# Expert stages of eight: the pairs' weighted outputs summed by TensorE in PSUM instead of added by VectorE

## The chip, the cores and the metric

The kernel runs on one core of a Trainium2 chip, in one launch. The metric is device time in microseconds (us) of that core, from the start of the program to its end. A profiled execution adds a trace of every instruction on TensorE (PE, its weight loads apart as PEld), VectorE (DVE), ScalarE (ACT), GpSimd (POOL) and the queue engine SyncE (SP), and the clock that TensorE was granted.

## What is computed

A small vision network of four layers runs on an input of 2 x 16 x 16 tokens with 64 channels, all in float32. Each layer has a mixing part (a selective state scan over four directions; neighbourhood attention; a content-dependent 3 x 3 filter; a plain channel projection) and then a mixture of experts with a residual. The change concerns the experts. For the first three layers the experts' part reduces to this, with `E = 8` experts, hidden size 256, and a weight per token and expert that is zero for all experts but the one or two chosen:

```python
out = jnp.zeros_like(xf)
for e in range(E):
    h = act(xf @ W1[e] + b1[e])                 # gelu, gelu, relu
    out = out + w_dense[:, e:e + 1] * (h @ W2[e] + b2[e])
t = t + out
```

The fourth layer has 16 experts with a gated hidden layer of 128 and no bias; it keeps its way of summing.

## The kernel before

**Staging.** The program is one chain: each part normalises the tokens, turns them so that channels lie on partitions, and computes on all 512 tokens at once. Each engine has its own stream of instructions in the order written, and waits on semaphores. There are no loops over data blocks beyond the experts: the first 180 us are the scan, then come the expert stage f=0, the attention, expert stage f=1, the filter, f=2, the projection and f=3, one after the other.

**An expert stage of eight (f = 0, 1, 2).** Experts are handled in pairs, p = 0 to 3; the two experts of a pair lie on the two halves of the 128 partitions. For each pair:

- `hidden(p)` on TensorE (L836, L837) makes the hidden layer in PSUM banks 1 to 4, and ScalarE applies the activation (L541) into a ring of eight tiles in SBUF.
- `down(p)` on TensorE (L856) multiplies it back to 64 channels per expert, into PSUM bank 5 or 6 by turns (5 + p % 2). It ends with `y_ready`.
- `weights(p)` on TensorE (L875) spreads the pair's router weights over the partitions, into bank 7; ScalarE copies them to the SBUF tile `wb[:, p]` (L555), which ends with `wb_sb`. For p = 0 it first turns the weights (L864), and waits until VectorE has copied them (L1255).
- `combine(f, p)` on VectorE (L1264) adds the bias to the bank and multiplies by the weights. The result goes to `acc` for p = 0, else to one of two tiles `tmp`; it ends with `comb`. For p = 1 and 2 VectorE then adds `tmp` to `acc` (L1268); the last of these additions ends with `acc_ready`.

At the end TensorE sums the two halves of the partitions and turns the result back to tokens on partitions, with the constant `stack_i` as the moving operand: four matmuls on `acc` after `acc_ready` (L909), four on the last pair's `tmp` after its `comb` (L913), all accumulated in bank 0. VectorE adds that to the residual (L1189; in f=2 after five instructions that replace non-finite values, from L1282), and the next normalisation begins.

**Order around the change.** The order on TensorE is written out by hand: `hidden(0)`, `hidden(1)`, `down(0)`, `hidden(2)`, `down(1)`, `weights(0)`, `hidden(3)`, `weights(1)`, `down(2)`, `weights(2)`, the first half of `down(3)`, `weights(3)`, the second half of `down(3)`, then L909 and L913. After L913 TensorE runs idle matmuls that keep its clock up (L628, 17 of them, 23 after f=2) until the normalised tokens arrive to be turned (L637). `down(p)` for p = 2 and 3 waits for the `comb` of pair p - 2, whose bank it overwrites.

A float32 matmul of the program shows in the trace as two rows for its passes, each with a weight load of its own: the four matmuls of L909 are eight rows.

Of the kernel before, what the change touches and what calls it, by code (L numbers as in the profile page):

```python
# [34 lines left out]
P = 128  # L35
BATCH, SIDE, CH = 2, 16, 64
TOKENS = BATCH * SIDE * SIDE
TB = TOKENS // P
# [44 lines left out]
def build(nc, d, out):  # L83

    ctx = ExitStack()
    with ctx:
# [9 lines left out]
        def bank(i):  # L96
            return ps[:, i, :]
# [24 lines left out]
        ident, anti, stack_i = k32("ident"), k32("anti"), k32("stack_i")  # L122
# [86 lines left out]
        wb = view(4096, 4096).rearrange("p (q l) -> p q l", q=8)  # L209
        acc = view(8192, 512)  # L210
        tmp = view(8704, 1024).rearrange("p (r l) -> p r l", r=2)
# [55 lines left out]
        hid_ps, hid_ready, y_ready, wb_ps, wb_sb, comb = (sem(n) for n in ("hid_ps", "hid_ready", "y_ready", "wb_ps", "wb_sb", "comb"))  # L267
        acc_ready, out_ps, gate_ready = sem("acc_ready"), sem("out_ps"), sem("gate_ready")
# [355 lines left out]
        def _(pe):  # L624
# [29 lines left out]
            for k in range(DIRS):  # L654
                last = pe.matmul(bank(5)[:, k * P:(k + 1) * P], w_xdt[:, k], w_dt[:, k], start=True, stop=True)
# [9 lines left out]
            for s in range(TAPS):  # L665
                dy, dx = divmod(s, 3)
                last = pe.matmul(bank(3), w_conv[:, s], xp[:, :, dy:dy + SIDE, dx:dx + SIDE],
                                 start=(s == 0), stop=(s == TAPS - 1))
# [140 lines left out]
            for t in range(TB):  # L809
                last = pe.matmul(bank(1)[:, t * CH:(t + 1) * CH], gated[:, t * P:(t + 1) * P], w_out[:], start=True, stop=True)  # L810
# [3 lines left out]
            def experts(f):  # L814
                n, e_n = LN_OF_FFN[f], E_OF[f]
                pairs = e_n // 2
                base, base_w = 16 * f, 4 * f
                got(f"wr_{f}", f"w2_{f}", f"w1_{f}")
                turn(n)
                turned(n)  # L820
                for t in range(TB):
                    last = pe.matmul(bank(7)[:, t * e_n:(t + 1) * e_n], xt[:, t * P:(t + 1) * P], wr[f][:], start=True, stop=True)  # L822
                last.then_inc(logits, 1)
                if f == 0:
                    pe.wait_ge(w1_scaled, 1)
                per = 16 // pairs

                def hidden(p):

                    for q in range(0, per, 2 if f < 3 else 1):  # L830
                        j = per * p + q
                        if f < 3:
                            if j >= 4:
                                pe.wait_ge(hid_ready, base + j - 2)
                            blk = 4 * p + q // 2
                            pe.matmul(bank(1 + j % 4), w1_block(f, blk), xt[0:CH], start=True, stop=True).then_inc(hid_ps, 1)  # L836
                            pe.matmul(bank(2 + j % 4), w1_block(f, blk + 2), xt[CH:P], start=True, stop=True).then_inc(hid_ps, 1)  # L837
                        else:
                            if j > 2:
                                pe.wait_ge(hid_ready, base + j - 1)  # L840
                            pe.matmul(bank(gate_bank(j)), w1_block(f, j), xt[0:CH], start=True, stop=True)  # L841
                            pe.matmul(bank(gate_bank(j) + 1), w1_block(f, 16 + j), xt[CH:P], start=True, stop=True)\  # L842
                              .then_inc(hid_ps, 1)

                def down(p, between=False):

                    if p >= 2:
                        pe.wait_ge(comb, base_w + p - 1)
                    for q in range(per):
                        if between and q == per // 2:  # L850
                            weights(p)
                        j = per * p + q
                        blk = 4 * p + 2 * (q % 2) + q // 2 if f < 3 else j
                        pe.wait_ge(hid_ready, base + j + 1)
                        o = CH * (q % 2)
                        last = pe.matmul(ps[o:o + CH, 5 + p % 2, :], w2[f][:, blk], hid[:, j % RING],  # L856
                                         start=(q < 2), stop=(q >= per - 2), skip_group_check=True)
                    last.then_inc(y_ready, 1)

                def weights_turn():  # L860

                    pe.wait_ge(w_ready, f + 1)
                    for t in range(TB):
                        last = pe.transpose(bank(7).bitcast(BF16)[0:PARTS * e_n, t * P:(t + 1) * P],  # L864
                                            wp[:, t, 0:PARTS * e_n], ident16)
                    last.then_inc(wt_ps, 1)

                def weights(p):

                    if p == 0:  # L870
                        weights_turn()
                        pe.wait_ge(wt_sb, f + 1)
                    else:
                        pe.wait_ge(wb_sb, base_w + p)
                    pe.matmul(bank(7), spread_w[e_n][0:PARTS * e_n, p], wt[0:PARTS * e_n, :], start=True, stop=True).then_inc(wb_ps, 1)  # L875

                hidden(0)
                if f == 2:
                    pe.wait_ge(oh_ready, 1)
                    for t in range(TB):  # L880
                        for t2 in range(t + 1):
                            last = pe.matmul(bank(0)[:, t * 8:t * 8 + 8], tri16 if t2 == t else ones16,
                                             oh16[:, t2 * 8:t2 * 8 + 8], start=(t2 == 0), stop=(t2 == t))
                    last.then_inc(count_ps, 1)
                if f < 3:
                    hidden(1)
                    down(0)
                    hidden(2)
                    down(1)
                    weights(0)  # L890
                    hidden(3)
                    weights(1)
                    down(2)
                    weights(2)
                    down(3, between=True)
                else:
                    for p in range(1, pairs):
                        hidden(p)
                        if p >= 2:
                            down(p - 2)  # L900
                            weights(p - 2)
                    for p in range(pairs - 2, pairs):
                        down(p, between=(p == pairs - 1))
                        if p < pairs - 1:
                            weights(p)

                pe.wait_ge(acc_ready, f + 1)
                for t in range(TB):
                    pe.matmul(bank(0)[:, t * CH:(t + 1) * CH], acc[:, t * P:(t + 1) * P], stack_i,  # L909
                              start=(t == 0), stop=False, skip_group_check=True)  # L910
                pe.wait_ge(comb, base_w + pairs)
                for t in range(TB):
                    last = pe.matmul(bank(0)[:, t * CH:(t + 1) * CH], tmp[:, (pairs - 1) % 2, t * P:(t + 1) * P], stack_i,  # L913
                                     start=False, stop=(t == TB - 1), skip_group_check=True)
                last.then_inc(out_ps, 1)
# [9 lines left out]
            for t in range(TB):  # L925
                for kb in range(2):
                    k0 = (t // 2) * SEQ + KEY_ROW0[t % 2] * SIDE + kb * KEY_HALF
                    last = pe.matmul(bank(5)[0:KEY_HALF, (2 * t + kb) * CH:(2 * t + kb + 1) * CH],
                                     xt[:, k0:k0 + KEY_HALF], w_v[:], start=True, stop=True)
# [54 lines left out]
            for a in range(2):  # L984
                pe.wait_ge(at_sb[a], 1)
                for t in range(TB):
                    last = pe.matmul(bank(1)[:, t * CH:(t + 1) * CH], at[:, a, t * P:(t + 1) * P], w_pr[:, a],
                                     start=(a == 0 and t == 0), stop=(a == 1 and t == TB - 1), skip_group_check=True)
# [35 lines left out]
        def _(dve):  # L1024
# [232 lines left out]
            def combine(f, p):  # L1257

                base_w, pairs = 4 * f, E_OF[f] // 2
                dve.wait_ge(wb_sb, base_w + p + 1)  # L1260
                dve.wait_ge(y_ready, base_w + p + 1)
                o = acc if p == 0 else tmp[:, p % 2]
                b2 = col(f"b2_{f}", p) if f < 3 else 0.0
                dve.scalar_tensor_tensor(out=o, in0=bank(5 + p % 2), scalar=b2, in1=wb[:, p],  # L1264
                                         op0=ALU.add, op1=ALU.mult).then_inc(comb, 1)
                if 0 < p < pairs - 1:
                    dve.wait_ge(comb, base_w + p + 1)
                    last = dve.tensor_tensor(acc, acc, tmp[:, p % 2], ALU.add)  # L1268
                    if p == pairs - 2:
                        last.then_inc(acc_ready, 1)  # L1270
                    else:
                        link(last)
# [279 lines left out]
```

## Time and profile before

| | |
|---|---|
| median of two runs | 379.62 us (377.01 and 382.23) |
| the profiled execution, its own time | 382.15 us |
| its span, first to last instruction | 380.3 us |
| mean granted TensorE clock, share of full speed | 0.856 |
| busy: PE, DVE, ACT, POOL | 294.0, 248.8, 147.0, 129.2 us |
| the chain that ended last, by engine | PE 44%, DVE 18%, POOL 9%, issue 7%, ACT 2% |

The busy share is an average over parts with different limits. VectorE carries most of the scan in the first half; TensorE most of the second half, where the expert stages lie. The chain of work that ended last is followed back from the last instruction, at each step to what released it; a line that stands in it with its duration lies on the path that sets the end. Lines of before (L856, L1264) and of after differ from line 876 on: L909 and L913 become L923 and L927, L1264 and L1268 become L1278 and L1282, L1189 becomes L1203.

### The profile page before, as it was taken

To read this page: it belongs to the slowest core of one execution; us is meant where nothing else is said; L and a number is where in the kernel's file an instruction comes from. 1 tells how busy PE (TensorE), PEld (TensorE's weight loads), DVE (VectorE), ACT (ScalarE), POOL (GpSimd) and SP (SyncE) were. 2 spreads that over 40 slices of the span, in tenths; PEclk is the share of its full clock that TensorE was granted. 3 is DMA by queue.
4 is the path that set the end of the run, shared out by engine and by line. 5 is a ranking of instruction groups with operands and counts; after the bars stand their busy time and mean duration, and the time that the engine had idled before them with its cause. 6 is when DMAs were issued, how large, how long until landed. Compare 5 with 4: busy or idle time off the path is not lost.

```text
span 380.3 us, 4365 instructions
## 1 busy us (share of the span) xinstructions
PE 294.0 (77%) x1574; PEld 129.4 (34%) x1582; DVE 248.8 (65%) x471; ACT 147.0 (39%) x285; POOL 129.2 (34%) x78
## 2 busy tenths in 40 slices
PE   6996452535375676968689989998999999987996
PEld 3332010100011113411343468986324642443332
DVE  2227699969999999898741666533334451657585
ACT  1157333322153352235046357632563036503452
POOL 3000155498579798657900105221001010020000
PEclk9698558656688688569969999999799999999999
DMA  7950000000000000000400000000000000000000
GB/s 259 354 229 0 2 0 1 0 0 2 0 1 0 3 0 2 0 2 2 164 0 2 0 0 3 3 0 2 0 0 3 0 0 2 0 0 2 2 0 14
DMA packets 4983, 9.97 MB, mean 26 GB/s; under 512 B 2673, under 2 KB 3249, under 8 KB 4706
## 3 DMA queue, kind: packets, MB, share of 16 engines
q1 hardware_dynamic: 4962, 9.70, 7.3%
q8 instruction: 12, 0.20, 0.2%
q14 instruction: 9, 0.07, 0.1%
HBM read 9.57 MB, written 0.13 MB: 26 GB/s over the span
## 4 chain that ended last, share of the span: by engine, by line
PE 44%; DVE 18%; POOL 9%; issue 7%; ACT 2%; DVEq 0%; POOLq 0%
DVE arena L1164 8%; PE ps L856 8%; PE ps L836 6%; POOL arena L421 5%; PE ps L628 4%; PE ps L967 4%; PE ps L841 3%; DVE arena L1154 2%; PE ps L955 2%; POOL bias L438 2%; PE ps L875 2%; PE ps L713 1%; PE ps L941 1%; PE ps L822 1%; PE ps L738 1%
## 5 line engine op out<-in xcount | busy, mean ns | idle before, releaser
L421 POOL TENSOR_TENSOR arena<-arena 128x1024 f32<-128x1024 f32 x31 | 74.2, 2399 | 51.6 <-DVE arena L1164 51.5
L738 PE MATMUL ps<-arena,c 32*128 32x512 bf16 (+1 forms) x384 | 41.5, 522 | 61.5 <-DVE arena L1154 51.2
L1164 DVE TENSOR_TENSOR_SCAN arena<-ps,arena 128x1024 f32<-128x1024 f32 x32 | 72.9, 2279 | 0.1
L523 ACT ACTIVATE ps<-ps,aneg 128x510 f32<-128x510 f32 x64 | 39.6, 656 | 84.3 <-PE ps L738 84.3
L397 POOL TENSOR_TENSOR rstd<-ve,mhalf 128x4 f32<-128x4 f32 (+1 forms) x8 | 8.7, 1088 | 113.7 <-DVE ve L1059 113.0
L1154 DVE TENSOR_TENSOR arena<-ps,arena 128x1024 f32<-128x1024 f32 x32 | 38.5, 1204 | 8.3 <-PE ps L738 4.8
L738 PEld LDWEIGHTS ps<-arena,c 32*128 32x128 bf16 x384 | 9.2, 107 | 102.3 <-DVE arena L1154 69.9
L628 PE MATMUL ps<-idle 128*128 128x512 bf16 x147 | 35.7, 395 | 2.0 <-POOL idle L400 1.3
L780 PE MATMUL ps<-arena,c 128*32 128x512 f32 x128 | 26.2, 848 | 0.9 <-POOL arena L421 0.8
L856 PE MATMUL ps<-arena 128*64 128x512 f32 x96 | 25.6, 611 | 0.1
L466 ACT ACTIVATE xt<-ps 64x256 f32<-64x256 f32 (+1 forms) x8 | 3.0, 381 | 58.1 <-PE ps L637 58.1
L541 ACT ACTIVATE arena<-ps,cols 128x512 f32<-128x512 f32 x32 | 20.1, 686 | 11.8 <-PE ps L837 11.7
L628 PEld LDWEIGHTS ps<-idle 128*128 128x128 bf16 x155 | 15.4, 103 | 20.8 <-issue 4.9
L836 PE MATMUL ps<-xt,arena 64*128 64x512 f32 x32 | 18.9, 720 | 0.3 <-ACT arena L541 0.2
L837 PE MATMUL ps<-xt,arena 64*128 64x512 f32 x32 | 18.9, 719 | 0.0
L841 PE MATMUL ps<-xt,arena 64*128 64x512 f32 x32 | 17.3, 664 | 2.0 <-DVE arena L1381 2.0
L455 POOL TENSOR_TENSOR arena<-arena,rrec 128x704 f32<-128x704 f32 x8 | 10.9, 1359 | 23.1 <-DVE rrec L1314 23.1
L555 ACT ACTIVATE arena<-ps 128x512 f32<-128x512 f32 x20 | 11.9, 598 | 14.8 <-PE ps L875 14.8
L842 PE MATMUL ps<-xt,arena 64*128 64x512 f32 x32 | 17.5, 672 | 0.0
L1264 DVE SCALAR_TENSOR_TENSOR arena<-ps,cols,arena 128x512 f32<-128x512 f32 x12 | 9.0, 751 | 10.8 <-ACT arena L555 10.1
L1255 DVE COPY arena<-ps 24x512 bf16<-24x512 bf16 (+1 forms) x4 | 1.7, 413 | 21.6 <-PE ps L864 21.6
L1065 DVE TENSOR_SCALAR xn<-x,mv,rstd 128x64 f32<-128x64 f32 (+1 forms) x32 | 10.1, 457 | 8.0 <-POOL rstd L397 8.0
(215 smaller groups left out, 516.7 us busy)
## 6 DMA issues: line engine op xcount, KB each, us to landing
arena<-in_w SPq DMA_DIRECT2D x5, 512.0 KB, 5.9
bias<-in_rpb SPq DMA_DIRECT2D x1, 1408.0 KB, 9.8
w<-in_w SPq DMA_DIRECT2D x2, 512.0 KB, 7.6
arena<-in_w SPq DMA_DIRECT2D x1, 1024.0 KB, 10.6
c<-in_c SPq DMA_DIRECT2D x1, 740.0 KB, 5.6
c<-in_c SPq DMA_DIRECT2D x1, 608.0 KB, 6.4
arena<-in_w_conv SPq DMA_DIRECT2D x1, 576.0 KB, 4.5
w_bc<-in_w_bc SPq DMA_DIRECT2D x1, 512.0 KB, 5.4
```

Source lines behind the costliest of these rows:

```text
L421: pool.tensor_tensor(hc[:, i % HC_SLOTS], states[i % 4], c_all, ALU.mult).then_inc(hc_done, 1)
L523: act.activation(a, a, ACT.Exp, scale=aneg[:, q:q + 1]).then_inc(exp_done, 1)
L541: act.activation(hid[:, j % RING], bank(1 + j % 4), func, bias=b1).then_inc(hid_ready, 1)
L628: pe.matmul(bank(into), idle[:, 0:P], idle[:], start=True, stop=True)
L738: done.append(pe.matmul(dst, spread[rows_, m], src, start=(part == 0), stop=(part == PARTS - 1)))
L780: last = pe.matmul(ps[32 * g:32 * g + 32, 6, :], state_sum[:, m], hc[:, i % HC_SLOTS, s], start=False, stop=(q == PAIRS // 2 - 1), skip_gr ...
L836: pe.matmul(bank(1 + j % 4), w1_block(f, blk), xt[0:CH], start=True, stop=True).then_inc(hid_ps, 1)
L837: pe.matmul(bank(2 + j % 4), w1_block(f, blk + 2), xt[CH:P], start=True, stop=True).then_inc(hid_ps, 1)
L841: pe.matmul(bank(gate_bank(j)), w1_block(f, j), xt[0:CH], start=True, stop=True)
L856: last = pe.matmul(ps[o:o + CH, 5 + p % 2, :], w2[f][:, blk], hid[:, j % RING], start=(q < 2), stop=(q >= per - 2), skip_group_check=True)
L1154: dve.tensor_tensor(states[i % 4], ps[:, 4:6, :], b_all, ALU.mult).then_inc(mul_done, 1)
L1164: dve.tensor_tensor_scan(h, decay_banks(i).rearrange("p s l -> p (s l)"), h, 0.0, ALU.mult, ALU.add).then_inc(scan_done, 1)
```

## The change

For f = 0, 1 and 2 `combine` writes each pair's weighted output over the weights that it has just used, `wb[:, p]`, instead of `acc` and `tmp`, and VectorE's two additions are left out. A new function `out_sum(p)` on TensorE does for each pair what L909 did for the sum of three pairs: four matmuls on `wb[:, p]`, accumulated in bank 0, after that pair's `comb`. The calls for pairs 0 and 1 stand between `weights(2)` and the first half of `down(3)`, those for pairs 2 and 3 at the end. `down(3)` no longer waits for `comb` itself, as `out_sum(1)` ahead of it does. Stage f=3 stays as it was; since it is now the only one that raises `acc_ready`, it waits for 1 instead of 4.

```diff
@@ down @@
-                    if p >= 2:
+                    if p >= 2 and (f == 3 or p == 2):
                         pe.wait_ge(comb, base_w + p - 1)
@@ after weights @@
+                def out_sum(p):
+
+                    pe.wait_ge(comb, base_w + p + 1)
+                    for t in range(TB):
+                        last = pe.matmul(bank(0)[:, t * CH:(t + 1) * CH], wb[:, p, t * P:(t + 1) * P], stack_i,
+                                         start=(p == 0 and t == 0), stop=(p == pairs - 1 and t == TB - 1), skip_group_check=True)
+                    if p == pairs - 1:
+                        last.then_inc(out_ps, 1)
@@ the order of f < 3 @@
                     weights(2)
+                    out_sum(0)
+                    out_sum(1)
                     down(3, between=True)
+                    out_sum(2)
+                    out_sum(3)
+                    return
...
-                pe.wait_ge(acc_ready, f + 1)
+                pe.wait_ge(acc_ready, 1)
@@ combine @@
-                o = acc if p == 0 else tmp[:, p % 2]
+                o = wb[:, p] if f < 3 else acc if p == 0 else tmp[:, p % 2]
                 b2 = col(f"b2_{f}", p) if f < 3 else 0.0
                 dve.scalar_tensor_tensor(out=o, in0=bank(5 + p % 2), scalar=b2, in1=wb[:, p],
                                          op0=ALU.add, op1=ALU.mult).then_inc(comb, 1)
-                if 0 < p < pairs - 1:
+                if f == 3 and 0 < p < pairs - 1:
```

On TensorE, at the end of stage f=0, this stands in a row before, from `weights(2)` on (with the semaphores that an instruction waits for):

```order
L875 MATMUL ps<-arena,c 128x512 [waits wb_sb]
L856 MATMUL ps<-arena,w_0 64x512 [waits hid_ready,comb]
L856 MATMUL ps<-arena,w_0 64x512 [waits hid_ready]
L875 MATMUL ps<-arena,c 128x512 [waits wb_sb]
L856 MATMUL ps<-arena,w_0 64x512 [waits hid_ready] x2
L909 MATMUL ps<-c,arena 128x64 [waits acc_ready]
L909 MATMUL ps<-c,arena 128x64 x3
L913 MATMUL ps<-c,arena 128x64 [waits comb]
L913 MATMUL ps<-c,arena 128x64 x3
L628 MATMUL ps<-idle 128x512 [waits l_w_pr,l_w_v,l_w_qk]
```

And this after, at the same place:

```order
L875 MATMUL ps<-arena,c 128x512 [waits wb_sb]
L881 MATMUL ps<-c,arena 128x64 [waits comb]
L881 MATMUL ps<-c,arena 128x64 x3
L881 MATMUL ps<-c,arena 128x64 [waits comb]
L881 MATMUL ps<-c,arena 128x64 x3
L856 MATMUL ps<-arena,w_0 64x512 [waits hid_ready] x2
L875 MATMUL ps<-arena,c 128x512 [waits wb_sb]
L856 MATMUL ps<-arena,w_0 64x512 [waits hid_ready] x2
L881 MATMUL ps<-c,arena 128x64 [waits comb]
L881 MATMUL ps<-c,arena 128x64 x3
L881 MATMUL ps<-c,arena 128x64 [waits comb]
L881 MATMUL ps<-c,arena 128x64 x3
```

Eight matmuls of 64 columns now stand ahead of the two halves of `down(3)`, and the eight at the end stay eight: 16 in place of 8 in the stage. The same holds for f=1 and f=2.

On VectorE, the same stage before, from the copy of the turned weights to the residual:

```order
L1255 COPY arena<-ps 24x512 [waits wt_ps]
L1264 SCALAR_TENSOR_TENSOR arena<-ps,cols,arena 128x512 [waits y_ready,wb_sb] x2
L1268 TENSOR_TENSOR arena<-arena 128x512 [waits comb]
L1264 SCALAR_TENSOR_TENSOR arena<-ps,cols,arena 128x512 [waits y_ready,wb_sb,dve_step]
L1268 TENSOR_TENSOR arena<-arena 128x512 [waits comb]
L1264 SCALAR_TENSOR_TENSOR arena<-ps,cols,arena 128x512 [waits y_ready,wb_sb]
L1189 TENSOR_TENSOR x<-x,ps 128x256 [waits out_ps]
```

And after:

```order
L1269 COPY arena<-ps 24x512 [waits wt_ps]
L1278 SCALAR_TENSOR_TENSOR arena<-ps,cols,arena 128x512 [waits y_ready,wb_sb] x4
L1203 TENSOR_TENSOR x<-x,ps 128x256 [waits out_ps]
L1061 BN_STATS stats<-x 128x6 [waits resid]
L1061 BN_STATS stats<-x 128x6 x3
```

The two additions between the four multiplications are gone, and with them the wait of the third for the first addition (`dve_step`).

## Rows read from the trace of the kernel before

**Rows 1.** The page: span, and busy us with share and instructions.
```profile
span 380.3 us, 4365 instructions
PE 294.0 (77%) x1574; PEld 129.4 (34%) x1582; DVE 248.8 (65%) x471; ACT 147.0 (39%) x285; POOL 129.2 (34%) x78
```

**Rows 2.** The chain, end of f=0: start us, us, engine, line, how many.
```profile
210.48 0.32 PE ps L875
210.80 1.01 PE ps L856 x4
211.81 0.32 PE ps L875
212.13 1.01 PE ps L856 x4
213.13 1.04 PE ps L909 x8
214.17 0.99 PE ps L913 x8
215.16 0.05 issue
215.22 3.62 PE ps L628 x16
```

**Rows 3.** The chain, the same two pieces of f=1 and f=2.
```profile
285.92 1.04 PE ps L909 x8
286.96 0.99 PE ps L913 x8
...
328.36 1.04 PE ps L909 x8
329.40 1.01 PE ps L913 x8
```

**Rows 4.** VectorE's timeline, end of f=0: start, us, operation, [idle before <- releaser].
```profile
207.05 0.75 DVE L1264 SCALAR_TENSOR_TENSOR arena<-ps,cols,arena 128x512 f32<-128x512 f32 x1 [1.11 <-ACT arena L555]
209.28 0.75 DVE L1264 SCALAR_TENSOR_TENSOR arena<-ps,cols,arena 128x512 f32<-128x512 f32 x1 [1.49 <-ACT arena L555]
210.07 0.69 DVE L1268 TENSOR_TENSOR arena<-arena 128x512 f32<-128x512 f32 x1
211.52 0.75 DVE L1264 SCALAR_TENSOR_TENSOR arena<-ps,cols,arena 128x512 f32<-128x512 f32 x1 [0.76 <-ACT arena L555]
212.31 0.69 DVE L1268 TENSOR_TENSOR arena<-arena 128x512 f32<-128x512 f32 x1
213.25 0.75 DVE L1264 SCALAR_TENSOR_TENSOR arena<-ps,cols,arena 128x512 f32<-128x512 f32 x1 [0.25 <-PE ps L856]
215.20 0.42 DVE L1189 TENSOR_TENSOR x<-x,ps 128x256 f32<-128x256 f32 x1 [1.20 <-PE ps L913]
```

**Rows 5.** TensorE's timeline at the same place.
```profile
212.06 1.08 PE L856 MATMUL ps<-arena,w 128*64 128x512 f32 x4
213.06 1.10 PE L909 MATMUL ps<-c,arena 128*128 128x64 f32 x8
214.06 1.10 PE L913 MATMUL ps<-c,arena 128*128 128x64 f32 x8
```

**Rows 6.** ScalarE's timeline there: weight copies for pairs 2 and 3.
```profile
210.84 0.60 ACT L555 ACTIVATE arena<-ps 128x512 f32<-128x512 f32 x1 [0.43 <-PE ps L875]
212.16 0.60 ACT L555 ACTIVATE arena<-ps 128x512 f32<-128x512 f32 x1 [0.73 <-PE ps L875]
212.78 1.28 ACT L569 ACT_TABLE_LOAD   x1
```

**Rows 7.** Stretches: us, each engine's busy us (instructions), PEclk, DMA share, GB/s.
```profile
210.00:215.00 5.00, 5.00 (x30) 2.49 (x27) 2.92 (x5) 2.88 (x4) 0.00 (x0) 1.00 0.00 0
265.00:270.00 5.00, 5.00 (x15) 2.19 (x15) 2.28 (x12) 1.93 (x4) 0.00 (x0) 0.50 0.01 3
270.00:275.00 5.00, 5.00 (x20) 1.48 (x18) 1.47 (x9) 3.23 (x7) 0.00 (x0) 0.84 0.00 0
350.00:355.00 5.00, 4.91 (x16) 1.62 (x16) 2.17 (x11) 1.19 (x2) 0.00 (x0) 0.66 0.00 0
```

**Rows 8.** TensorE's timeline: `hidden` in f=1 at half and at full clock.
```profile
268.25 1.06 PE L836 MATMUL ps<-xt,arena 64*128 64x512 f32 x1
269.10 1.07 PE L836 MATMUL ps<-xt,arena 64*128 64x512 f32 x1
...
274.63 0.59 PE L836 MATMUL ps<-xt,arena 64*128 64x512 f32 x1
275.06 0.59 PE L836 MATMUL ps<-xt,arena 64*128 64x512 f32 x1
```

**Rows 9.** TensorE's timeline ahead of f=1: the attention's projection, then idle matmuls.
```profile
257.31 2.00 PE L987 MATMUL ps<-w_pr,arena 128*128 128x64 f32 x16
259.37 2.75 PE L628 MATMUL ps<-idle 128*128 128x512 bf16 x12
```

**Rows 10.** The line L909: weight loads and matmuls, duration ns min/median/max.
```profile
L909 PEld LDWEIGHTS ps<-c,arena x32: 186/192/192, 213.1 to 376.2; 128*128 128x128 f32 x32
L909 PE MATMUL ps<-c,arena x32: 275/275/323, 213.1 to 376.3; 128*128 128x64 f32 x32
```

## Prediction

> **What bounds the kernel now.** I read the page first: VectorE is busy 248.8 us and TensorE 294.0 of 380.3 [rows 1], so the shares alone would let one believe that work moved off VectorE is a gain. They are averages over the whole program. The change touches only the ends of three expert stages, so I went to the chain of work that ended last, at the end of f=0. From `weights(2)` to the residual it is TensorE's alone, piece after piece: `weights(2)`, four rows of `down(3)`, `weights(3)`, four rows more, L909 and L913, each beginning where the last ended, 4.7 us in all [rows 2]. Over the stretch of 210 to 215 us TensorE is busy for 5.00 of 5.00 us and VectorE for 2.92 [rows 7]. The stretch is bound by TensorE. The same two closing pieces stand in the chain of f=1 and f=2 with the same durations [rows 3], so what holds for f=0 holds three times.
>
> Then VectorE's own timeline there: its waits. Each L1264 was released by ScalarE's weight copy or by TensorE, after 0.25 to 1.49 us of idling, and never by the addition ahead of it [rows 4].
>
> **What is removed.** Six additions, 0.69 us each, two in each stage: 4.1 us of VectorE's time. I cost them at nothing. The first ends at 210.76, and the L1264 behind it waits until 211.52 for the copied weights. The second runs from 212.31 to 213.00 [rows 4], while TensorE does the second half of `down(3)`, from 212.06 until L909 starts at 213.06 [rows 5]. That cover is nearly used up: the addition ends 0.06 us before the instruction that needs it. If it had been a little later it would have been on the path, and its removal a gain; as it is the gain lies between nothing and 0.06 us a stage, as L909 begins 1.00 us after the four rows of L856 do, and the four rows of the first half before `weights(3)` also take 1.01 in the chain [rows 2, 5]. So L909 was not held up.
>
> **What is added.** Each stage had eight matmuls on `stack_i`, and now has 16. Eight program matmuls are 16 rows. Eight rows of this form take 1.04 us in L909 and 0.99 in L913 in the chain [rows 2, 3], and the two groups start 1.00 us apart [rows 5]. So `out_sum(0)` and `out_sum(1)` cost 2 x 1.0 = 2.0 us a stage. The operand is another tile of the same shape and the clock is full there [rows 7], so I take the row's own price.
>
> Can they fill a wait? TensorE has none after `weights(2)` [rows 2]. They stand ahead of `down(3)`, in program order, and all that is behind them moves back by 2.0 us: `down(3)`, `weights(3)`, the weight copy, the last `comb`. `out_sum(0)` and `out_sum(1)` wait for the `comb` of pairs 0 and 1, which end at 207.80 and 210.03 [rows 4]; TensorE comes to them at about 210.7 and 211.7, so neither wait holds anything. `down(3)` loses a wait that was over already (the same 210.03 against its start at 210.73, that is 210.80 by the chain).
>
> **The tail.** `out_sum(2)` takes the place of L909 and needs the `comb` of pair 2, over at 212.27 [rows 4], some 2.8 us before TensorE gets there. `out_sum(3)` takes the place of L913: the last L1264 began 0.19 us after `down(3)` had ended and took 0.75 [rows 4, 5], that is 0.94, and the 1.0 us of `out_sum(2)` covers it as L909 did. Nothing is gained or lost. The residual, at 215.20 before, should come at 217.2.
>
> **What follows.** ScalarE's copy for pair 3, 212.16 before, comes 2.0 us later, and the table load behind it [rows 6] too; nothing needs that table before the tokens are turned: it was loaded at 214.06 and the turning began behind the idle matmuls, at 218.84 [rows 2], so 4.8 us of cover, and both ends shift alike. The 17 idle matmuls start when `out_sum(3)` is through, as they started behind L913, and the normalisation starts at the same moment: both shift together. VectorE writing over its own input `wb[:, p]` I cost at nothing: L1268 writes over its input `acc` too and takes 0.69, less than the 0.75 of L1264, which writes elsewhere [rows 4]; by these two rows the bound is from -0.06 to 0.06 us on the four, and only the last lies anywhere near the path. Stage f=3 has the same instructions.
>
> **Sum.** 3 x 2.0 = +6.0 us. Bounds: if a weight load could hide fully, a row would cost no less than its columns: 512 columns take 0.43 us at full clock [rows 8], 64 then 0.053, 16 rows 0.86 us, three stages +2.6. On the other side the longest reading is 1.04 for each group, +6.2, and with a change of kind of matmul at each edge of the inserted group (`weights(3)`, one bf16 row of 512 columns, takes 0.32 between the halves of `down(3)`, and such a row among its like in L628 takes 3.62 / 16 = 0.23 [rows 2]: 0.1 for the change) +0.1 a stage: +6.5.
>
> The Trainium skill, page "TensorE: Matmul & The Clock Gate", section "Back-to-back issue gap", gives a gap of N / 2.4 + 2.5 ns at full clock, for N moving columns; for 64 columns that is an estimate of 29 ns a row, 0.47 us for 16 rows and +1.4 in all. The same page's section "LDWEIGHTS (loading the stationary operand)" prices a weight load by the stationary columns, P / 1.2 ns, 107 ns for 128. The trace agrees with the second: the loads of L909 last 192 ns, overlapped [rows 10], and eight rows take 1.0 us, 125 ns for one. By the first the change would be within 0.4%, by the second 1.6% slower.
>
> Against its own execution, 382.15 us, the sum gives 388.2. That execution is 2.5 us above the median shown, 379.62; of the three times known two are at 382.2 and one at 377.0, and nothing says which a new run will take. I start from the mean of the three, 380.5, and forecast **386.5 us**.
>
> **Rivals.**
>
> *The clock falls in a new place: slower by more.* In f=1 TensorE was granted 0.50, that is 1.2 of 2.4 GHz, from 265 to 270, and 0.84 over the next 5 us [rows 7], and the matmuls of `hidden` came 0.85 us apart instead of 0.43 [rows 8]. At a share c the work of 5 us would take 5c at full clock, so this cost 2.5 + 0.8 = 3.3 us. Ahead of it lay 16 rows of just this form (64 columns, 2.00 us) and 12 idle matmuls [rows 9], then the thin work of a router. The change puts such a stretch in three more times. Against it: 16 of these rows end each stage before too, and the clock stayed at 1.00 behind them. If one such fall is added: 6.0 + 3.3 on 380.5, 389.8. Chance 0.16.
>
> *A fall of the clock goes away: not slower.* All that lies behind f=0 shifts by 2, 4 and 6 us. If the half clock of 265 to 270 does not occur, 3.3 us come back, and of the shorter one at 350 to 355 (0.66 [rows 7]) 5 x 0.34 = 1.7. Both together leave 6.0 - 5.0 = +1.0: 381.5 us, no change. Chance 0.11.
>
> *The weight loads hide.* Rows then cost their columns: +2.6, 383.1 us. L909 and L913 speak against it, eight in a row at 1.0 us. Chance 0.04. By the gap that the page of the Trainium skill named above gives for moving columns it would be +1.4, 381.9.
>
> *VectorE was the bound after all: faster.* L909 would have waited for the second addition, and without it the sum would start sooner. Its price is one addition, 0.69 us in each of three stages, -2.1, if the added matmuls cost nothing on top; it decides from the point at which the addition ends later than `down(3)`. It ends 0.06 earlier [rows 4, 5]. 378.4 us, chance 0.03.
>
> **Chances and range.** My forecast has 0.66, with its own range from 384 to 388.5, bounds of the row price and the two levels of the starting time taken in. With the two clock rivals the range is 381.5 to 390. A change of 2% is 7.6 us, about what a measurement of this kernel can tell from none. Slower by more needs a fall of the clock or the upper bounds with an unlucky start: 0.16 + 0.09 of the forecast's own = 0.25. Faster by 2% I give no more than the last rival has, 0.03. The rest, 0.72, is within 2%.
>
> **What would show it.** In the profile after: 96 rows of the new line L881 with about 1.0 us for each eight; PE's instructions up by 48 and its busy time up by about 6; VectorE's down by 6 and 4.1 us, with no shortening of the path. From the start of `weights(2)` to the residual in f=0, 4.8 us before (210.41 to 215.20), 6.8 after, the same in f=1 and f=2. The chain there should still be TensorE's without a gap, and the L1278 of pair 3 still released by L856. I am wrong if the inserted 16 rows take much less than 2.0 us, if TensorE stands before them on `comb`, or if the granted clock behind a stage differs.

## The result and the profile after

The changed kernel takes 384.79 us in the median of 11 runs (383.06 to 385.90), the kernel before, in the same comparison, 379.97 in 10 (377.01 to 382.23). The ratio is 1.0117 with a 95% interval of 1.0085 to 1.0149: slower by 1.2%, 4.4 us of 379.97 (3.2 to 5.7). That is within the 2% that count as no change. Forecast were 386.5 us and +6.0. The profiled execution took 385.20 us, 3.05 more than that of before. Some executions of either kernel run in a slower state; the ratios, and the medians of e6 and e7 below, are of the others alone.

The page of the profile of the changed kernel: span, busy time by engine, and the chain by engine.

```profile
span 383.4 us, 4452 instructions
...
PE 294.5 (77%) x1622; PEld 133.0 (35%) x1630; DVE 244.6 (64%) x465; ACT 146.7 (38%) x285; POOL 129.2 (34%) x78
...
PE 45%; DVE 17%; POOL 9%; issue 7%; ACT 3%; DVEq 0%; POOLq 0%
```

Against [rows 1] TensorE has 48 instructions more, VectorE six fewer and 4.2 us less. The span grew all the same: VectorE was relieved where TensorE did not wait for it.

The chain of the changed kernel at the end of f=0 (start us, us, engine, line, how many), where [rows 2] stood before:

```profile
210.06 0.32 PE ps L875
210.37 1.93 PE ps L881 x16
212.30 1.01 PE ps L856 x4
213.31 0.32 PE ps L875
213.63 1.01 PE ps L856 x4
214.63 2.03 PE ps L881 x16
216.66 0.05 issue
216.72 3.62 PE ps L628 x16
```

Every piece of before is there with the same duration, and one is new, 1.93 us long: the 16 rows of `out_sum(0)` and `out_sum(1)`. The last 16 rows take 2.03, as L909 and L913 did with 1.04 and 0.99. In f=1 and f=2 the chain has the same pair of pieces:

```profile
282.86 1.93 PE ps L881 x16
...
287.12 2.03 PE ps L881 x16
...
327.23 1.93 PE ps L881 x16
...
331.50 2.04 PE ps L881 x16
```

VectorE's timeline at the end of f=0, in place of [rows 4] (start, us, operation, [idle before <- releaser]):

```profile
206.62 0.75 DVE L1278 SCALAR_TENSOR_TENSOR arena<-ps,cols,arena 128x512 f32<-128x512 f32 x1 [1.11 <-ACT arena L555]
208.85 0.75 DVE L1278 SCALAR_TENSOR_TENSOR arena<-ps,cols,arena 128x512 f32<-128x512 f32 x1 [1.48 <-ACT arena L555]
211.04 0.75 DVE L1278 SCALAR_TENSOR_TENSOR arena<-ps,cols,arena 128x512 f32<-128x512 f32 x1 [1.43 <-ACT arena L555]
214.75 0.75 DVE L1278 SCALAR_TENSOR_TENSOR arena<-ps,cols,arena 128x512 f32<-128x512 f32 x1 [2.96 <-PE ps L856]
216.70 0.42 DVE L1203 TENSOR_TENSOR x<-x,ps 128x256 f32<-128x256 f32 x1 [1.20 <-PE ps L881]
```

The releasers are the same as before. Where the additions stood VectorE now idles: ahead of the third multiplication 1.43 us instead of 0.76, ahead of the fourth 2.96. The multiplication that writes over its own input takes 0.75, as before. From the start of `weights(2)`, 209.99 in TensorE's timeline below, to the residual at 216.70 are 6.71 us; before it was 4.79.

```profile
209.99 0.38 PE L875 MATMUL ps<-arena,c 24*128 24x512 bf16 x1
210.30 2.00 PE L881 MATMUL ps<-c,arena 128*128 128x64 f32 x16
212.23 1.08 PE L856 MATMUL ps<-arena,w 128*64 128x512 f32 x4
```

Three times 1.93 are 5.8 us, and the profiled executions differ by 3.05. The granted clock tells most of the rest. These are the stretches of [rows 7] in f=1 and f=3 of the changed kernel (each engine's busy us, then PEclk, DMA share, GB/s):

```profile
265.00:270.00 5.00, 3.90 (x21) 1.96 (x20) 2.78 (x15) 2.18 (x6) 0.00 (x0) 1.00 0.00 0
270.00:275.00 5.00, 4.88 (x22) 1.47 (x20) 1.39 (x9) 3.34 (x6) 0.00 (x0) 1.00 0.00 0
...
350.00:355.00 5.00, 3.17 (x12) 1.14 (x12) 4.60 (x17) 1.40 (x3) 0.00 (x0) 0.84 0.00 0
355.00:360.00 5.00, 4.29 (x19) 1.31 (x17) 2.37 (x6) 1.79 (x3) 0.00 (x0) 0.82 0.00 0
```

In the trace of before f=1 began at half clock, 1.2 of 2.4 GHz; here it ran at 1.00, and its way from the router to `weights(2)` took 16.72 us instead of 18.95. That gives 2.2 us back; another 0.7 lies ahead of the stages, as the router of f=0 began at 190.97 instead of 191.63. The fall in f=3 is there in both.

### The profile page after: what moved, and what is told of

Its sections match the earlier page's. It is cut to its first block, busy times and chain, and to the rows that moved or that the text cites. A ratio compares the mean times of both kernels' runs of the same rounds, so it can differ in the third digit from the quotient of the medians.

```text
span 383.4 us, 4452 instructions
## 1 busy us (share of the span) xinstructions
PE 294.5 (77%) x1622; PEld 133.0 (35%) x1630; DVE 244.6 (64%) x465; ACT 146.7 (38%) x285; POOL 129.2 (34%) x78
## 4 chain that ended last, share of the span: by engine, by line
PE 45%; DVE 17%; POOL 9%; issue 7%; ACT 3%; DVEq 0%; POOLq 0%
PE ps L856 8%; DVE arena L1178 7%; PE ps L836 5%; POOL arena L421 5%; PE ps L628 4%; PE ps L981 4%; PE ps L881 3%; PE ps L841 3%; DVE arena L1168 2%; PE ps L969 2%; PE ps L738 2%; POOL bias L438 2%; ACT arena L541 2%; PE ps L875 2%; PE ps L955 1%
## 5 line engine op out<-in xcount | busy, mean ns | idle before, releaser
L856 PE MATMUL ps<-arena 128*64 128x512 f32 x96 | 25.7, 612 | 0.1
L841 PE MATMUL ps<-xt,arena 64*128 64x512 f32 x32 | 17.2, 661 | 2.0 <-DVE arena L1395 2.0
L842 PE MATMUL ps<-xt,arena 64*128 64x512 f32 x32 | 17.5, 669 | 0.0
L836 PE MATMUL ps<-xt,arena 64*128 64x512 f32 x32 | 16.4, 622 | 0.9 <-ACT arena L541 0.6
L837 PE MATMUL ps<-xt,arena 64*128 64x512 f32 x32 | 16.4, 622 | 0.0
```

## The experiments

The theory (A): the change costs 1.93 us of TensorE's time at the end of each of three stages, the additions were free, and what is missing from 5.8 us is the clock's. The rivals: VectorE did hold the end of a stage (e1); the rows cost less than 1.93 (B, a third of the measured 4.5 us; C, hidden weight loads); the clock's part is chance.

**e1: the additions alone taken out.**

```diff
-                pe.wait_ge(acc_ready, f + 1)
+                pe.wait_ge(*((acc_ready, 1) if f == 3 else (comb, base_w + 3)))
...
-                if 0 < p < pairs - 1:
+                if f == 3 and 0 < p < pairs - 1:
```

> The kernel before without VectorE's two additions in stages f=0 to 2; TensorE starts L909 on the comb of pair 2. Pairs 1 and 2 are left out of the sum. Theory A (the additions lay under down(3)): no change, within 0.5 us of before, and weights(2) to the residual stays 4.8 us in each stage. Rival (VectorE held the end of a stage): up to 0.69 us less a stage, 2.1 us less.

Measured: ratio 0.9985 (0.9949 to 1.002). The end of each stage takes 4.78 us in the trace, as before. TensorE's and VectorE's timelines of e1 at the end of f=0:

```profile
212.27 1.08 PE L856 MATMUL ps<-arena,w 128*64 128x512 f32 x4
213.28 1.10 PE L909 MATMUL ps<-c,arena 128*128 128x64 f32 x8
214.27 1.10 PE L913 MATMUL ps<-c,arena 128*128 128x64 f32 x8
```

```profile
211.68 0.75 DVE L1264 SCALAR_TENSOR_TENSOR arena<-ps,cols,arena 128x512 f32<-128x512 f32 x1 [1.43 <-ACT arena L555]
213.46 0.75 DVE L1264 SCALAR_TENSOR_TENSOR arena<-ps,cols,arena 128x512 f32<-128x512 f32 x1 [1.03 <-PE ps L856]
215.41 0.42 DVE L1189 TENSOR_TENSOR x<-x,ps 128x256 f32<-128x256 f32 x1 [1.20 <-PE ps L913]
```

L909 now finds its operand ready at 212.43 and begins where it did, 1.01 us after the four rows of L856. The additions were worth nothing. The rival of 2.1 us, 0.55%, lies just outside the interval, and the trace excludes it.

**e4 and e5: the change in one stage alone**, f=0 in e4 and f=2 in e5 (`NEW`, here of e4, names the stages, and takes the place of `f < 3` and `f == 3` throughout the change).

```diff
+NEW = (0,)
...
-                o = wb[:, p] if f < 3 else acc if p == 0 else tmp[:, p % 2]
+                o = wb[:, p] if f in NEW else acc if p == 0 else tmp[:, p % 2]
```

> The change made in stage f=0 alone. Theory A: 1.9 us more at the end of f=0, 2.2 us back in f=1, about 0.3 us less than before. Rival B (each stage costs 1.5 us, a third of the measured 4.5, and nothing comes back): 1.5 us more.

> The change made in stage f=2 alone. Theory A: 1.9 us more and nothing back, as f=1 lies ahead of it; the half clock in f=1 stays. Rival B (1.5 us for each stage, nothing back): 1.5 us more. Against e4_f0_only, theory A wants a difference of 2.2 us between the two, rival B none.

Measured: 1.0039 (1.0002 to 1.0076) and 1.0059 (1.0017 to 1.010), that is +1.5 (0.1 to 2.9) and +2.2 us (0.6 to 3.8). In the traces the changed stage ends in 6.71 us and each other one in 4.78. So the price of a stage is its own and brings nothing along in the stages behind. The 0.3 us less that A wanted for e4 did not come; B's +1.5 did, but not by B's mechanism, as the trace has 1.93 for the stage. The difference between the two, 0.8 us, is too small for its error to tell A's 2.2 from B's none.

**e3: everything behind f=0 shifted by idle matmuls.**

```diff
-WARM_NORM = [0, 23, 17, 13, 17, 17, 23, 17]
+WARM_NORM = [0, 23, 24, 13, 17, 17, 23, 17]
```

> The kernel before with seven more idle matmuls ahead of the attention (24 in place of 17), which moves all that follows by 7 x 0.216 = 1.5 us and changes nothing in the expert stages. Theory A (the change costs 1.93 us a stage, and the half-clock stretch around 265 us in f=1 goes away because everything after f=0 starts later): f=1 at full clock, 1.5 - 2.2 = 0.7 us less than before. Rival B (the fall in f=1 comes by chance or belongs to the work itself): it stays as often as before, 1.5 us more.

Measured: 1.002 (0.9987 to 1.0053), +0.8 us (-0.5 to 2.0). B's 1.5 lies inside the interval, A's -0.7 just outside. In its trace the half clock in f=1 is there, for a shorter time than in the first trace of before (18.06 us from router to `weights(2)`). This part of theory A was in doubt from here on.

**e2: the inserted rows doubled**, into columns of bank 0 that nothing reads.

```diff
                     out_sum(0)
                     out_sum(1)
+                    out_sum(0, 256)
+                    out_sum(1, 256)
```

> The changed kernel with the eight matmuls of pairs 0 and 1 issued a second time behind the first, into columns of the bank that nothing reads: the inserted 16 rows of each stage become 32. Theory A (a row costs 0.112 us, 16 rows without a break 1.8): weights(2) to the residual 6.7 + 1.8 = 8.5 us in each stage, 5.4 us more than the changed kernel. Rival B (a third of the measured 4.5 us, 1.5 for a stage): 4.5 us more. Rival C (weight loads hide behind each other): 2.6 us more.

Measured: 391.74 us, 1.0307 (1.025 to 1.0363) of before. The clean number is in the trace, TensorE's timeline at the end of f=0:

```profile
210.45 0.39 PE L875 MATMUL ps<-arena,c 24*128 24x512 bf16 x1
210.77 3.79 PE L881 MATMUL ps<-c,arena 128*128 128x64 f32 x32
214.48 1.08 PE L856 MATMUL ps<-arena,w 128*64 128x512 f32 x4
```

From `weights(2)` to the residual, which VectorE began at 218.95, are 8.50 us, and the same in f=1 and f=2: 1.79 more than in the changed kernel, 16 x 0.112. So the first 16 rows cost 16 x 0.112 = 1.79 and 0.14 for the two edges. B and C, which wanted 1.5 and 0.9 a stage, are out. The time itself is 7.6 us above the changed kernel's 384.11 in the same comparison (e8), where A wanted 5.4. Of the 7.8 us between the two traces 5.4 are the added rows; the clock adds 2.2 to e2 in f=1 and takes 1.7 off in f=3 (table below), and 1.9 lie ahead of the router of f=0 (191.46 against 189.55), in the scan, which the edit doesn't touch.

**e6 and e7: more idle matmuls ahead of f=0 and f=1**, in the kernel before and in the changed one.

```diff
-WARM_NORM = [0, 23, 17, 13, 17, 17, 23, 17]
+WARM_NORM = [0, 32, 17, 17, 17, 17, 23, 17]
```

> The kernel before with more idle matmuls ahead of f=0 (32 in place of 23) and of f=1 (17 in place of 13), in waits of TensorE of 2.0 and 0.5 us. Theory A (the half clock early in f=0 and f=1 follows from those idle stretches): both stretches at full clock, 2 to 5 us less than before. Rival: the clock falls all the same, 0.3 to 0.6 us more.

> The changed kernel with the same idle matmuls as e6_warm_before. Theory A (the change costs 1.93 us a stage, and 1.3 us of it come back at the median only because f=1 falls to half clock less often): with the clock alike in both, 5.8 us more than e6_warm_before. Rival B (1.5 us for each stage, and the clock has no part): 4.5 us more.

Measured: e6 takes 375.86 us, 0.9894 of before (0.9851 to 0.9937); e7 381.67, 1.0065 (1.0029 to 1.0102). Between them lie 5.8 us by the medians, 6.5 by the ratios. With neither trace at half clock behind the beginning of f=0, the difference is nearer to 5.8 than to 4.5, though intervals of 0.4% on both sides do not exclude the latter. From the router of f=0 to the end the two traces differ by 6.19 us: 5.79 at the ends of the three stages, 0.40 in the beginning of f=0, no more than 0.01 anywhere else. (The trace of e7 is of an execution of 385.52 us; what it has beyond this lies ahead of that router, which began at 194.19 against 189.98 in e6.)

**e8 to e12: more traces of both kernels**, unchanged.

> The changed kernel once more, beside the others on one chip, for a second trace of it. Theory A: weights(2) to the residual 6.7 us in all three stages, and f=1 at full clock again, as its beginning lies at another place against the clock's changes than before. Rival (chance): the half clock in f=1 may be there. Time 4.5 us above before by either.

> The kernel before once more, for a second trace. Theory A (the change gives 1.3 to 2.2 us back in f=1, because the clock falls there in most executions of before and in none of after): the half clock early in f=1 is there, and router to weights(2) of f=1 takes 18.1 to 18.9 us. Rival B (it falls by chance in one trace): 16.7 us.

> The kernel before, a third trace. Theory A: as for the second, 18.1 to 18.9 us in f=1 in at least two of the three new traces. Rival B: 16.7 us in most.

> The kernel before, a fourth trace. Theory A: as for the second and third. Also open: whether f=3 falls to half clock in before (12.2 us from its router to the first weights matmul) or not (10.5 us); neither theory says.

> The changed kernel, a third trace. Theory A: f=1 at full clock again, 16.7 us from router to weights(2), and 6.7 us from weights(2) to the residual in each of the three stages. Rival B: f=1 at half clock for a part, 18.1 us or more.

Measured: e8 takes 384.11 us, 1.0114 (1.0077 to 1.015), the same as the first comparison. e9, e10 and e11 are single executions of before, of 379.46, 377.70 and 378.78 us, and e12 is one of the changed kernel, of 386.93. The table has us between starts in TensorE's and VectorE's timelines, `r` for the first router matmul (L822) of a stage and `w` for a weights matmul (L875), the first one in f=3:

| trace | end of f=0, 1, 2: `weights(2)` to the residual (f=2: to the first of the five instructions ahead of it) | f=1, r to `weights(2)` | f=3, r to w | from r of f=0 to the end |
|---|---|---|---|---|
| before | 4.79, 4.78, 4.78 | 18.95 | 12.19 | 188.7 |
| before, e9 | 4.78, 4.78, 4.78 | 18.12 | 10.49 | 186.5 |
| before, e10 | 4.79, 4.78, 4.79 | 16.72 | 10.50 | 185.0 |
| before, e11 | 4.79, 4.79, 4.78 | 16.72 | 10.50 | 185.0 |
| changed | 6.71, 6.71, 6.72 | 16.72 | 12.15 | 192.5 |
| changed, e8 | 6.71, 6.71, 6.71 | 16.72 | 12.19 | 192.4 |
| changed, e12 | 6.71, 6.71, 6.71 | 17.31 | 10.49 | 191.1 |
| e4 (f=0 changed) | 6.71, 4.78, 4.78 | 16.72 | 10.49 | 187.0 |
| e5 (f=2 changed) | 4.78, 4.78, 6.71 | 18.06 | 10.49 | 188.3 |
| e2 (twice) | 8.50, 8.50, 8.50 | 18.95 | 10.50 | 198.4 |

The first column never moves but by the change. The next two have a full-clock value, 16.72 and 10.49, and a few longer ones. The stretches of e10 and of e12 in f=1 show both cases, and that either kernel can have either:

```profile
265.00:270.00 5.00, 4.39 (x20) 1.22 (x19) 3.63 (x21) 4.14 (x8) 0.00 (x0) 1.00 0.00 0
```

```profile
270.00:275.00 5.00, 5.00 (x18) 1.48 (x16) 3.44 (x20) 3.56 (x7) 0.00 (x0) 0.66 0.00 0
```

A wanted the half clock in f=1 in most traces of before and in none of after. It is in two of four of before, and in one of three of after for a short time; f=3 has it in one of four and in two of three. So that part of theory A falls as it was stated: the 2.2 us that came back in the first pair of traces are in good part the luck of that pair. Over all traces but e6 and e7 the fall in f=1 is there in five of the seven with f=0 unchanged ahead of it (18.07 us in e1, 18.06 in e3) and in two of the five with f=0 changed; so few do not tell a rate from chance. From the router of f=0 to the end, where the change lies, the four traces of before average 186.3 us and the three of the changed kernel 192.0: 5.7 more, clock falls included.

What stays open is the 1.4 us between these 5.8 and the 4.4 of the timed runs (0.85% to 1.49%, where 5.8 would be 1.52%). Two comparisons gave nearly the same ratio. The time of the scan ahead of f=0, which the change doesn't touch, moves by as much between executions of one kernel: the router of f=0 began at 190.97 and 189.55 in the first two traces of the changed one (at 194.07 in e12, whose 386.93 us lie above each of its other runs) and from 190.96 to 192.03 in the four of before. The runs of before alone spread over 377 to 382. So the scan, or the rate of the clock's falls, could hold the 1.4 us; no run here pins it down.

## Why the prediction came out as it did

- **What bounds the stage's end: right.** TensorE's chain without a gap, before and after, and VectorE's relief worth nothing (e1).
- **The removed additions at nothing, 0 to 0.06 us a stage: right.** L909 began no earlier without them, although they ended only 0.06 us ahead of it.
- **The added rows at 2.0 us a stage: right in kind, slightly too large.** Measured are 1.93, in each of eleven changed stage ends (three each in the changed kernel, e8 and e12, one each in e4 and e5). The term was twice the 1.00 us from the start of L909 to that of L913. Eight rows at 0.112 are 0.90; the rest is the edge at the start of a group and a short wait of L913 (below), which 16 rows in one piece do not pay twice. The sum of the three stages is 5.8 instead of 6.0.
- **The lower bound, weight loads that hide: excluded.** A row costs 0.112 us in a run of 32 as in one of eight, over twice the 0.053 of its columns. That the load sets this price is seen in two other lines of before, both at a granted clock of 1.00. The router's rows (L822) have 8 moving columns and the same 128 stationary ones and start 0.11 us apart all the same; the attention's (L928) have 64 moving and 88 stationary columns and start 0.078 us apart. The Trainium skill, page "TensorE: Matmul & The Clock Gate", section "LDWEIGHTS (loading the stationary operand)", gives P / 1.2 ns for P stationary columns, an estimate of 107 ns for 128; the 112 ns of the trace are 5% above it. By that figure the 48 added rows come to 5.1 us, 1.3%; the 1.6% that the prediction puts beside it follow from its own 125 ns a row. The formula of the same page's section "Back-to-back issue gap", an estimate of 29 ns for 64 columns, is four times too small here: the section gives it for an isolated matmul and says itself that it counts no weight load.

TensorE's timeline of before, these two lines (start, us, line, operation, stationary rows*columns, moving operand):

```profile
221.79 1.40 PE L928 MATMUL ps<-w_v,xt 128*88 128x64 f32 x16
...
308.90 1.03 PE L822 MATMUL ps<-wr,xt 128*128 128x8 f32 x8 [0.61 <-DVE xt L1074]
```

- **Waits, the tail and what follows: right but for some 0.05 us that both kernels pay.** `out_sum(0)` to `out_sum(2)` never stood on `comb`. The last group did: in before the multiplication of pair 3 ended at 214.00 and L913 began at 214.06 [rows 4, 5], 0.16 us after the row ahead of it instead of 0.11, and `out_sum(3)` does the same (multiplication over at 215.50, first row at 215.56). So the 1.0 us of the group ahead does not quite cover that multiplication, where the prediction held that it does; with the same wait in both kernels nothing is gained or lost by the change. The multiplication of pair 3 was still released by L856, and the residual came 2.14 us after the last 16 rows had begun (214.56 in TensorE's timeline, 216.70), as before (213.06 and 215.20 [rows 4, 5]). The idle matmuls and the normalisation shifted together: from the residual of f=0 to the router of f=1 are 49.05 us in both.
- **The starting time: a miss of size.** 380.5 was taken as the mean of three times, and the median of the ten runs is 379.97. With the price's 0.2 that explains 0.7 of the 1.7 us by which 386.5 was too high. The other 1.0 belongs to the open part above, which by the ratio is 1.4.
- **The clock as a rival: the mechanism is real, its sign was not to be had.** A fall of the clock in f=1 did go away in the first trace, and gave back 2.2 us where 3.3 was reckoned from the granted shares; over all traces such a fall costs 0.6 to 2.2 (17.31 to 18.95 against 16.72). The other rival, a new fall right behind the inserted rows, is in no trace: the attention, the filter and f=2 ran at full clock in all three of the changed kernel.
- **A sign that failed.** PE's busy time was to grow by about 6 us and grew by 0.5 [rows 1]. The rows are there, but a matmul counts longer at half clock, so the sum moved with the clock as well: the 32 matmuls of `hidden` in L836 took 18.9 us before (L837, beside it, the same), and 16.4 after.

The lines of `hidden` by form, of before and of the changed kernel, and that of the new rows (busy us, mean ns of one):

```profile
L836 PE MATMUL ps<-xt,arena 64*128 64x512 f32 x32 | 18.9, 720 | 0.3 <-ACT arena L541 0.2
```

```profile
L836 PE MATMUL ps<-xt,arena 64*128 64x512 f32 x32 | 16.4, 622 | 0.9 <-ACT arena L541 0.6
...
L881 PE MATMUL ps<-c,arena 128*128 128x64 f32 x96 | 12.3, 280 | 0.0
```

## What to carry to other kernels

Moving work from a busy engine to another pays only where the first one is waited for: the question is not which engine has the larger share, but whose piece ends last in that stage, and here the additions ran under matmuls that were on the path. Float32 matmuls with 64 moving columns and 128 stationary ones of their own cost here what their weight loads cost, so summing four tiles by TensorE takes twice the time of summing two, however short the moving side is. And where a clock moves the whole by several us, a change of one or two per cent is read from the segment that it touches, which repeated to 0.01 us in every trace, rather than from the total.

## What the runs showed that was not expected

More idle matmuls in TensorE's waits gave time back: with nine more ahead of f=0 and four more ahead of f=1, e6 is 1.1% faster than the kernel before (0.63% to 1.49%) and is the fastest version of this study. Between the changed kernels with and without them (e7 and e8) lie 0.5%. TensorE's timeline of e6, ahead of the router of f=0:

```profile
179.89 7.07 PE L628 MATMUL ps<-idle 128*128 128x512 bf16 x31
187.07 0.41 PE L637 MATMUL ps<-c,xn 128*128 128x128 f32 x2
```

In before TensorE idled 2.04 us ahead of L637 there; in e6 the idle matmuls last until it, and f=0 starts faster, though not yet at full clock. The granted clock from 190 to 195 us, in e6 and then in the second trace of before (e9):

```profile
190.00:195.00 5.00, 5.00 (x20) 2.26 (x20) 2.71 (x15) 2.40 (x5) 0.00 (x0) 0.69 0.00 0
```

```profile
190.00:195.00 5.00, 4.32 (x16) 2.92 (x18) 2.00 (x11) 0.00 (x0) 0.00 (x0) 0.51 0.00 0
```

From the router of f=0 to `weights(2)` e6 takes 17.33 us, where the four traces of before take 18.78 to 19.04. These 1.5 to 1.7 us are what the traces tie to the idle matmuls. The rest of the 4 us they do not: in e6 the last matmuls of the scan (L810) began at 178.95 us, ahead of the added ones, where in the four traces of before they began between 179.93 and 181.01, and f=1 is at full clock in two of the four traces of before as well.
